# A graph network on one core: edge scatters shared out differently among the experts' tiles, and two loads and two buffers moved

## The diff under test

An alone tile gets 13 scatters instead of 14, and a shared tile 15 before its first add and 8 before its second, instead of 13 and 7. The load of the first of the second experts' weights and the store of the zero sums now stand behind the load of the records and ahead of the wait for the last add; before they stood behind the last store of the node table. VectorE's memset of the zero sums moves ahead of its wait for TensorE's last product. The buffers `nT` and `table_rows` no longer lie at the end of the zone, where the weights land, but in the buffers of the odd messages.

```diff
-SCATTERS, SHARED_SCATTERS = 14, (13, 7)
+SCATTERS, SHARED_SCATTERS = 13, (15, 8)
...
-        nz = zone_of(zone + ZONE - 3072, 3072)
-        nT = [nz(512) for _ in range(2)]
-        table_rows = [nz(512) for _ in range(4)]
...
-        msg_pair = [carve(2048, ln_at + 2048 * i) for i in range(2)] + [ring(2048) for _ in range(2)]
+        msg_odd = ring(4096)
+        nT = [msg_odd[:, i * 512:(i + 1) * 512] for i in range(2)]
+        table_rows = [msg_odd[:, i * 512:(i + 1) * 512] for i in range(2, 6)]
+        msg_pair = [carve(2048, ln_at + 2048 * i) for i in range(2)] + [msg_odd[:, 0:2048], msg_odd[:, 2048:4096]]
...
             v.wait_ge(v_low, ALONE * NCH)
             v.wait_ge(a_high, ALONE * NCH)
+            v.memset(ap=run_sum[NSUM - 1], constant=0.0).then_inc(v_zero, 1)
             v.wait_ge(p_part, begun[FT])
             v.wait_ge(d_late, 64)
-            v.memset(ap=run_sum[NSUM - 1], constant=0.0).then_inc(v_zero, 1)
             edge_tables()
...
             s.wait_ge(d_scatter, 16 * EJ)
             s.dma_start(out=recs, in_=sorted_edges.rearrange("(p s) c -> p s c", p=128)).then_inc(d_rec, 16)
+            s.wait_ge(v_low, ALONE * NCH)
+            load_second(0)
+            s.wait_ge(v_zero, 1)
+            s.dma_start(out=sums[(STEPS - 1) * NP:], in_=run_sum[NSUM - 1]).then_inc(d_zero, 16)
             s.wait_ge(*added(FT - 1))
...
             for q in range(4):
                 s.wait_ge(d_tab[q], 16 * ((NT - q + 3) // 4))
-            load_second(0)
-            s.wait_ge(v_zero, 1)
-            s.dma_start(out=sums[(STEPS - 1) * NP:], in_=run_sum[NSUM - 1]).then_inc(d_zero, 16)
             for i in range(STEPS - 1):
```

## The computation

```python
x = x + segment_means(layernorm(x), graph)            # means over segments, gathered back
x = x + ffn(layernorm(x))                             # 8 experts, top 2 of a gate
#   logits = xf @ gate_w.T ; weights, indices = top_k(logits, 2) ; softmax
#   out += combine[:, e:e+1] * ((silu(xf @ w1[e].T) * (xf @ w3[e].T)) @ w2[e].T)
x = x + gnn(layernorm(x), edge_attr_4, edge_attr_8, edge_index, ...)
#   x0, x1 = lin(x0, x1, W_up0, W_up1)                # node rows, before the edges
#   tpw = mlp(edge_feats)                             # 8 -> 64 -> 64 -> 64 -> 512, for each edge
#   p1..p4 = products of tpw, x0[sender], x1[sender] and edge_attrs
#   msg = segment_sum(p, receiver) ; out = lin(msg) / 10
x = x + ffn2(layernorm(x)[None], expert_weights, expert_indices, w1, w2)   # 8 second experts, 512 rows
```

## Where the time went without the edit

| what | value |
|---|---|
| time, median of 3 runs | 1455.13 us (1453.69 to 1456.46) |
| the profiled execution's own time | 1453.65 us |
| its span | 1451.6 us |
| busy share of TensorE, VectorE, ScalarE, GpSimd | 94%, 80%, 69%, 63% |
| L1916, the scatters, on GpSimd | 320, 473.4 us busy, mean 1479 ns |
| L1926, the adds to the node sums, on GpSimd | 27, 51.4 us busy; idle before them 38.8 us, 21.7 of it until ScalarE's L1287 |
| landing of these adds, min, median, max | 4.4, 7.3, 13.8 us |
| last L1287 on ScalarE (result of the last tile) | starts at 784.4 us |
| SyncE's issues: records; second experts' weights; zero sums | 782.56; 833.53 and 833.91; 834.38 us |

### Its profile

How to read it: one execution, slowest core, us unless ns; L and a number is a source line. 1 busy time by engine, 2 the same in 40 slices (tenths; PEclk the granted TensorE clock), 3 DMA queues, 4 the chain that set the end, 5 groups by cost and what they waited for, 6 DMA issues and landing times.

```text
span 1451.6 us, 25388 instructions
## 1 busy us (share of the span) xinstructions
PE 1361.0 (94%) x8774; PEld 834.3 (57%) x8774; DVE 1166.1 (80%) x1633; ACT 1004.2 (69%) x2000; POOL 918.1 (63%) x762
## 2 busy tenths in 40 slices
PE   4947999999899999999998689999999999999999
PEld 3545747887388865888476534434444443436887
DVE  7888828997199955999289579999999999994565
ACT  6337727886288855888275569999999999884333
POOL 4126666888788888878886077777777777662000
PEclk9959999999999999999999899999999999999999
DMA  9438476359636766584614489898888889994321
GB/s 342 150 112 309 124 263 223 95 204 341 225 86 227 271 225 200 185 286 113 194 21 100 144 289 298 297 297 297 296 299 290 302 296 298 284 299 156 139 88 58
DMA packets 91607, 316.60 MB, mean 218 GB/s; under 512 B 23754, under 2 KB 25988, under 8 KB 80859
## 3 DMA queue, kind: packets, MB, share of 16 engines
q1 hardware_dynamic: 45832, 202.57, 37.2%
q0 software_dynamic: 45648, 112.41, 28.4%
HBM read 378.96 MB, written 77.16 MB: 314 GB/s over the span
## 4 chain that ended last, share of the span: by engine, by line
PE 68%; POOL 11%; DVE 9%; DMA 5%; issue 5%; ACT 1%; SPq 0%; DVEq 0%; POOLq 0%; ACTq 0%
PE pair L1610 22%; PE pair L1749 11%; POOL sorted_edges L1916 9%; PE pair L1767 7%; PE pair L1764 5%; PE pair L1647 4%; PE pair L1716 3%; PE pair L1855 3%; PE pair L1866 3%; PE pair L1664 2%; DMA arena<-node_table,arena 2%; PE pair L1601 2%; DMA node_sums<-arena 1%; PE pair L1809 1%; PE pair L1709 1%
## 5 line engine op out<-in xcount | busy, mean ns | idle before, releaser
L1916 POOL DMA_INDIRECT sorted_edges<-arena x320 | 473.4, 1479 | 108.9 <-issue 100.8
L910 DVE TENSOR_TENSOR weights_hl<-arena,weights_hl 128x1024 fp32r<-128x1024 f32 x342 | 405.4, 1223 | 63.6 <-ACT weights_hl L1241 61.1
L1949 POOL DMA_INDIRECT arena<-node_table,arena x352 | 335.4, 953 | 166.9 <-issue 79.6
L1241 ACT ACTIVATE weights_hl<-arena 128x1024 fp32r<-128x1024 f32 x342 | 351.9, 1060 | 47.8 <-PE pair L1610 47.6
L1610 PE MATMUL pair<-weights_hl,rows_hl 128*128 128x512 f32 x1368 | 327.8, 397 | 4.6 <-DVE rows_hl L915 1.7
L1053 DVE TENSOR_TENSOR arena<-pair,arena 128x768 f32<-128x768 f32 x352 | 319.2, 949 | 0.0
L1610 PEld LDWEIGHTS pair<-weights_hl,rows_hl 128*128 128x128 f32 x1368 | 253.3, 190 | 70.5 <-DVE weights_hl L910 10.6
L1749 PE MATMUL pair<-arena 64*128 64x512 f32 x704 | 194.0, 636 | 10.9 <-DVE arena L1053 7.0
L1610 PE MATMUL pair<-weights_hl,hidden_hl 128*128 128x512 f32 x684 | 165.7, 396 | 0.0
L1402 ACT ACTIVATE arena<-arena 128x32 f32<-128x32 bf16 x704 | 157.8, 314 | 1.7 <-DVE arena L1021 1.7
L1610 PEld LDWEIGHTS pair<-weights_hl,hidden_hl 128*128 128x128 f32 x684 | 125.0, 188 | 25.5
(11 more groups left out here) (287 smaller groups left out, 1530.9 us busy)
## 6 DMA issues: line engine op xcount, KB each, us to landing
arena<-in_w SPq DMA_DIRECT2D x73, 2048.0 KB, 8.7
arena<-in_w SPq DMA_DIRECT2D x85, 1024.0 KB, 9.3
sums<-arena SPq DMA_DIRECT2D x88, 512.0 KB, 6.1
other_down<-in_w SPq DMA_DIRECT2D x8, 1024.0 KB, 11.6
arena<-in_v SPq DMA_DIRECT2D x16, 512.0 KB, 4.5
pair_rows<-arena SPq DMA_DIRECT2D x1, 5934.0 KB, 26.3
arena<-pair_rows SPq DMA_DIRECT2D x23, 256.0 KB, 3.9
arena<-node_table,arena POOLq DMA_INDIRECT x352, 4.7
```

What stands on the lines that cost most here:

```text
L910: v.tensor_tensor(out=part[s][:, 1], in0=by_chunk(n)[4], in1=part[s][:, 0].bitcast(F32), op=ALU.subtract).then_inc(v_low, 1)
L1241: a.activation(out=part[s][:, 0], in_=cols, func=ACT.Copy).then_inc(a_high, 1)
L1916: g.indirect_dma_start(out=sorted_edges, out_offset=bass.IndirectOffsetOnAxis(ap=slot_i[:, j:j + 1], axis=0), in_=er[:, j, :], in_offset=N ...
L1949: g.indirect_dma_start(out=row, out_offset=None, in_=table, in_offset=bass.IndirectOffsetOnAxis(ap=senders[:, i:i + 1], axis=0)).then_inc( ...
```

## Forecast, written ahead of the run

It took GpSimd's finish to depend on the scatters left, so the shares cost nothing; +2 us for the moved loads and -1 us at the first gathers gave +1 us, for 1455.8 us, range 1451.5 to 1460.5.

## Timing with the edit

The edit cost 0.57% of the run time.

The changed kernel took 1463.88 us (median of 34 runs, 1452.81 to 1473.6), the kernel before 1455.17 us beside it (34 runs, 1450.57 to 1462.16). The ratio is 1.0057 (95% interval 1.0045 to 1.0069): slower by 8.7 us, and outside the range of 1451.5 to 1460.5 us that was given. The profiled execution took 1462.31 us, its span is 1460.3 us.

The account below looks back on a forecast made before the run.

Parts of the forecast that it names:

- The step that failed: GpSimd's queue in the experts' tiles: no wait after the last expert-row wait, so its finish depends on scatters left.
- the new shares: Scatters per tile on GpSimd: nothing expected; two more scatters in the 12.59 us wait leave over 9 us of it.
- Both counts: GpSimd's scatters, before and new kernel alike: 41 issued up to the last expert-row wait, 279 left after it.
- The moved loads: Weights and zero sums behind the records' load, beside the last node sum: 2 us charged, bounded by 5.9.
- 1 us back at the first gathers: Loads gone from beside the first gathers, 4.95 us on the chain against a 4.0 us median: 1 us comes back.
- The strongest way to slower: Last node sum, in the loads' company, takes 10.33 us instead of 4.41, little comes back: about 1461 us.

## Looking back

### Why the prediction was wrong

**The step that failed.** The prediction said that once GpSimd has had its last wait for an expert's row, at the first shared tile, it has no wait until the end of the scatters. So that end would depend on how many scatters are left and not on the tile they are filed under, and the new shares were put at nothing. Both counts were right, 41 scatters up to that wait and 279 behind it. But the profile before held two waits more between scatters, 2.21 and 3.51 us, booked to "issue" with no releaser, among 314 gaps of which nearly all are 0.3 us. Each of these holds ends 0.4 to 0.5 us behind the landing of the newest add to the node sums (the moment its semaphore has been raised in full). With 14 scatters a tile, three had gone out behind that add; with 13 and the shared tiles' 15 and 8, only one. So GpSimd stands still through more of the add's 10 us: 13.3 us in three holds in place of 5.1 us in two. The last scatter started at 789.49 in place of 779.94 us, and the add behind it 8.8 us late. This late end is the main cause of the 8.7 us.

**How far it is shown.** The new shares alone gave a ratio of 1.0043 (1.0015 to 1.0071), the moves alone 0.9991 (0.9967 to 1.0016). With 17 and 9 scatters in a shared tile and all else as changed, the long holds were gone and the kernel took 1448.93 us, 0.42% under the kernel before. That run also shortened the waits for rows and the scatters' own time, so it shows that the shares decide, and not that the holds alone do. For the holds speak the timelines. They grew by 8.2 us where the last scatter came 9.55 us later. Over the six traces with the old or the new shares, the holds go from 3.8 to 13.3 us and the last scatter's start from 778.3 to 790.4 us, while the start less the holds stays within 772.7 to 777.2 us. In the profile of the new shares alone one add landed in 5.7 us instead of 10.3, the holds were 8.7 us, and the last scatter was only 3.2 us late; that execution lost another 4.8 us behind the first gather, with the cause open. A small part of the whole change's loss was a wait that the old counts hid: GpSimd now also waits 3.2 us for a row at the second shared tile; the waits for rows together rose by 1.0 us.

**What stays open.** Why GpSimd holds a scatter in just these tiles is not settled. It isn't the number of indirect DMAs since the start: three or two more of them in the first wait left every hold where it was. In six traces 40 indirect DMAs lie between the add ahead of a shared tile and the held scatter. With 17 and 9 scatters in a shared tile the long holds went, as this count says, but a hold of 1.0 us stood at a distance of 58. With 15 and 9 the count gave the first held scatter but neither the length of its hold nor the time. That hold ended 4 us ahead of the add's landing and 0.48 us behind the landing of the scatter ahead of the add, and the next scatter was held until the add had landed. The count is a pattern, not a mechanism, and so is the distance to the DMA waited for: two places back with the new shares, four with the old.

**The moved loads.** The prediction charged 2 us for the weights and zero sums behind the records' load, beside the last add, and gave 1 us back at the first gathers. The two last adds grew by 1.6 us together, and VectorE's first product came 2.6 us sooner behind the first gather; the loop gave 0.9 us away again. Most of the cost fell on the add ahead of the last (11.59 us in place of 10.33): the moved loads were issued from 792.49 to 793.44 us and had landed by about 807 us, while the last add went out at 803.40 us. With the moves alone the ratio was 0.9991, so their sum was near nothing, as the prediction had it, by larger terms that cancel. That the second last add took 10.3 and 11.6 us beside the records' load fits what the Trainium skill says in DMA: Bandwidth & Descriptors, "Issuing engines are not separate DMA queues": DMAs issued by different engines run on the same 16 DMA engines and interleave. The trace agrees: in the profile before, the add at 759 us, which went out in a slice of the page in which the DMA engines moved only 21 GB/s, landed in 4.7 us.

**The strongest way to slower.** The prediction's strongest way to a slower time was the last add, taking 10.33 in place of 4.41 us beside the loads, for about 1461 us. That add took 4.79 us. The time went past 1461 us through the other half of the change, which had been given no price at all.

### What to carry to other kernels

A queue that looks busy to the end can hide waits in gaps without a releaser: list the gaps that are longer than the usual one and set their ends against the landings of the DMAs in flight, before calling its finish a matter of counts alone. When slow transfers (here an accumulating add of 10 us) and many small ones share one queue, how many small ones go out behind a slow one before the queue holds is a real parameter. Try neighbouring shares and read the gaps: with the moves alike, 14 scatters with 13 + 7, 13 with 15 + 8 and 13 with 17 + 9 do the same work and took 1453, 1464 and 1449 us.

### What the runs showed of the hardware that was not expected

GpSimd can stand still between two indirect DMAs that wait for nothing in the program, until an earlier DMA of its own queue has landed: 6.02 us up to 450.37 us in the changed kernel, with the landing of an accumulating add at 449.9 us. With 15 and 9 scatters in a shared tile it stood still 3.67 us up to 448.89 us, and a plain scatter had landed by 448.41 us. It does so in some places only. The add that went out at 503 us in the kernel before took 13.8 us to land, and no scatter behind it was held.
